# Attention and gated experts on one core: split gate broadcasts, q and k stacked through DRAM, squares on ScalarE and gate products on GpSimd

**Trace summary.** The page is one execution under the profiler, slowest core; times in us unless marked ns, Lnnn a source line. Parts: engine busy times, 40 slices in busy tenths (PEclk is TensorE's granted clock), DMA queues, the critical chain, the costliest instruction groups (busy, mean ns, idle before and its releaser), DMA issues.

```text
span 626.1 us, 5613 instructions
## 1 busy us (share of the span) xinstructions
PE 400.3 (64%) x1580; PEld 287.2 (46%) x1580; DVE 310.4 (50%) x552; ACT 203.9 (33%) x392; POOL 129.6 (21%) x117
## 2 busy tenths in 40 slices
PE   0526877688725646768985866672756566576664
PEld 0315554555514435546764654451444444454442
DVE  7779566663462332445653538532433434344343
ACT  3224325533503222244652523321232322323232
POOL 5164315120101010123221221210211212112121
PEclk9957567969657777778998976778878878778889
DMA  7792355142670121212322222222222222232221
GB/s 190 105 169 35 35 67 69 22 49 32 130 111 17 60 93 64 75 56 76 105 79 92 78 94 79 93 71 71 93 90 81 78 93 93 78 92 78 92 97 70
DMA packets 33952, 50.91 MB, mean 81 GB/s; under 512 B 3146, under 2 KB 15626, under 8 KB 33930
## 3 DMA queue, kind: packets, MB, share of 16 engines
q1 hardware_dynamic: 33930, 50.65, 33.1%
HBM read 39.16 MB, written 1.33 MB: 65 GB/s over the span
## 4 chain that ended last, share of the span: by engine, by line
DMA 30%; SPq 28%; PE 18%; DVE 11%; issue 7%; ACT 3%; POOL 1%; DVEq 0%; ACTq 0%; POOLq 0%
SPq L305 20%; DMA ex<-gates 17%; SPq L309 5%; DMA q_st<-nmax_lo 5%; DMA clip<-in_tiles 4%; DMA k_st<-qk_lo 3%; PE ps L1188 3%; PE ps L1243 3%; SPq L343 2%; DVE mx L867 2%; DVE scan L814 2%; DVE t_lo L1019 2%; DVE scan L1098 2%; SPq L351 2%; PE ps L1211 2%
## 5 line engine op out<-in xcount | busy, mean ns | idle before, releaser
L483 POOL TENSOR_TENSOR scan<-scan 128x512 f32<-128x512 f32 x68 | 72.8, 1071 | 372.9 <-ACT scan L647 361.0
L1321 PE MATMUL ps<-hid_hi,t_hi 128*128 128x512 f32 x136 | 71.0, 522 | 91.2 <-DVE t_lo L1019 91.2
L1103 DVE TENSOR_TENSOR qk_lo<-scan,qk_hi 128x512 fp32r<-128x512 f32 x68 | 70.4, 1036 | 70.3 <-ACT qk_hi L657 69.4
L1019 DVE TENSOR_TENSOR t_lo<-clip,t_hi 128x512 fp32r<-128x512 f32 x68 | 47.5, 699 | 102.8 <-ACT t_hi L637 102.7
L637 ACT ACTIVATE t_hi<-clip 128x512 fp32r<-128x512 f32 x68 | 42.6, 627 | 155.3 <-DMA clip<-in_tiles 140.4
L1321 PEld LDWEIGHTS ps<-hid_hi,t_hi 128*128 128x128 f32 x136 | 31.0, 228 | 117.6 <-DVE t_lo L1019 59.1
L1098 DVE TENSOR_TENSOR scan<-scan,ex 128x512 f32<-128x512 f32 x68 | 49.5, 728 | 64.6 <-DMA ex<-gates 42.9
L1211 PE MATMUL ps<-k_st,q_st 96*128 96x256 f32 x128 | 37.2, 384 | 61.5 <-DVE mx L867 53.8
L1332 PE MATMUL ps<-qk_hi,t_hi 128*128 128x512 f32 x136 | 64.3, 473 | 7.4 <-DVE qk_lo L1103 7.3
L1323 PE MATMUL ps<-hid_hi,t_lo 128*128 128x512 f32 x136 | 65.4, 481 | 0.0
L1322 PE MATMUL ps<-hid_lo,t_hi 128*128 128x512 f32 x136 | 64.7, 476 | 0.0
(11 more groups left out here) (123 smaller groups left out, 495.1 us busy)
## 6 DMA issues: line engine op xcount, KB each, us to landing
clip<-in_tiles SPq DMA_DIRECT2D x68, 256.0 KB, 14.6
ex<-gates SPq DMA_DIRECT2D x68, 256.0 KB
q_st<-qk_hi SPq DMA_DIRECT2D x16, 128.0 KB, 3.9
q_st<-qk_lo SPq DMA_DIRECT2D x16, 128.0 KB, 4.9
k_st<-qk_hi SPq DMA_DIRECT2D x16, 128.0 KB, 5.9
k_st<-qk_lo SPq DMA_DIRECT2D x16, 128.0 KB, 6.6
f_sb<-in_fT SPq DMA_DIRECT2D x4, 256.0 KB, 8.6
x_sb<-in_xT SPq DMA_DIRECT2D x4, 256.0 KB, 9.4
```

Source lines behind the costliest of these rows:

```text
L483: g.tensor_tensor(sq[:, k], relu[:, k], relu[:, k], ALU.mult).then_inc(sq_ready, 1)
L1103: TT(act_lo[:, k], act[:, k], act_hi[:, k].bitcast(F32), ALU.subtract).then_inc(act_lo_ready, 1)
L1321: mm(bank_h(bank), w_hi, x_hi, start=(c == 0), stop=False)
```

**Old kernel.**

- median time: 625.95 us
- profiled execution, its time / its span: 627.93 us / 626.1 us
- PE, VectorE, ScalarE, GpSimd busy: 64%, 50%, 33%, 21%
- mean granted TensorE clock: 0.793 of full speed
- DMA moved: 50.91 MB, mean 81 GB/s
- chain: SyncE issuing L305 (weights): 20%
- chain: transfers ex<-gates: 17%
- SyncE at L305 after 200 us, waiting for the weights' split: 148.8 us in 32 waits

**Reference program.**

```python
# x, f: (4, 256, 256)
r = bi_wkv(x, f, f, w, u, cond)                 # forward and backward scans over tokens, gated by sigmoid(x)
x = x + softmax_attention(r @ Wqkv.T + bqkv, heads=16, hd=16, scale=hd**0.5) @ Wproj.T + bproj
h = bi_wkv(x, f, f, w2, u2, cond)               # 1024 tokens of 256 channels
g = dense gates from a grouped top-k router     # 64 experts of width 64, 6 chosen for each token
a = relu(h @ w1[e].T) ** 2 * g[:, e]            # for every expert
x = x + sum_e(a @ w2[e]) + relu(h @ shared_up.T) ** 2 @ shared_down.T
```

**Modification.** The gate spread, one transfer with a pattern of 2 x 64 x 512, becomes two transfers of 64 x 512. In a dense unit the square moves from GpSimd to ScalarE and the product with the gates from VectorE to GpSimd. From batch 1 on, q and k go to DRAM in four stores a batch, and each stack is loaded from there in six transfers (before, eight from SBUF). The bias of v is projected once into the output bias, in place of a matmul a tile. Projections are spread over two slots, several jobs move to other slots, and the gap after the shared units grows from one slot to two.

```diff
-GAP = 1
+GAP = 2
...
+    qk_dram = nc.dram_tensor("qk_split", (2, B, KC, 2, HD, HB * S), F32, kind="Internal").ap()
...
             def load_spread(half, t, k):
-                sp.dma_start(spread[:, k], gates[t, :, half * HT:(half + 1) * HT].unsqueeze(1).broadcast_to([2, P // 2, HT])
-                             ).then_inc(ld_spread[k], 16)
+                for r in range(2):
+                    sp.dma_start(spread[r * (P // 2):(r + 1) * (P // 2), k],
+                                 gates[t, r, half * HT:(half + 1) * HT].unsqueeze(0).broadcast_to([P // 2, HT])
+                                 ).then_inc(ld_spread[k], 16)
...
+            def store_qk(b):
+                for w in range(2):
+                    for n, (part, ready) in enumerate(((qk_hi, qk_hi_ready), (qk_lo, qk_lo_ready))):
+                        sp.wait_ge(ready, 4 * b + 2 * w + 2)
+                        sp.dma_start(qk_dram[w, b, :, n].rearrange("t d (h s) -> (d h) t s", s=S),
+                                     part[:, w].bitcast(F32)).then_inc(st_qk[w], 16)
...
             def load_stack(b, half):
...
+                    if b > 0:
+                        sp.wait_ge(st_qk[w], 32 * b)
+                        src = qk_dram[w, b, half]
+                        width = STACK // (2, 4)[w]
+                        for r in range(0, STACK, width):
+                            rows = src.rearrange("n d s -> (n d) s") if w == 0 else src[r // (STACK // 2)]
+                            sp.dma_start((q_st, k_st)[w][r:r + width, n].rearrange("p h s -> p (h s)").bitcast(F32),
+                                         rows).then_inc(ld_stack[n], 16)
+                        continue
...
-            for s in range(HB - 1, HEAD + 1):
-                if s + 1 >= 2 * RING and s + 1 < HEAD:
-                    n = s + 1
+            for s in range(HB - 1, HEAD + 2):
+                n = s + RING + 2 - ENTRY - GAP
+                if 2 * RING <= n < HEAD:
                     next_raw(n, n % NT, n % RING)
-                n = s - 1
+                n = s + RING - ENTRY - GAP
...
# GpSimd
-            def square(n, k):
+            def gated(n, k, s, turns):
+                pool.wait_ge(sq_ready, n + 1)
+                pool.wait_ge(ld_spread[s], 32 * turns)
                 if not isinstance(n, int) or n >= 2:
-                    pool.wait_ge(act_ready, n - 1)
-                pool.wait_ge(relu_ready, n + 1)
-                g.tensor_tensor(sq[:, k], relu[:, k], relu[:, k], ALU.mult).then_inc(sq_ready, 1)
+                    pool.wait_ge(act_hi_ready, n - 1)
+                    pool.wait_ge(act_lo_ready, n - 1)
+                g.tensor_tensor(act[:, k], sq[:, k], spread[:, s], ALU.mult).then_inc(act_ready, 1)
...
# ScalarE, rectify
-                if not isinstance(n, int) or n >= 2:
-                    sc.wait_ge(sq_ready, n - 1)
                 bank = unit_bank(n) if isinstance(n, int) else k
                 a.activation(relu[:, k], bank_h(bank), ACT.Relu).then_inc(relu_ready, 1)
+                if not isinstance(n, int) or n >= 2:
+                    sc.wait_ge(act_ready, n - 1)
+                sc.wait_ge(relu_ready, n + 1)
+                a.activation(sq[:, k], relu[:, k], ACT.Square).then_inc(sq_ready, 1)
...
# VectorE, every unit
-            def gated(n, k, s, turns):
...
-                TT(act[:, k], sq[:, k], spread[:, s], ALU.mult).then_inc(act_ready, 1)
...
# TensorE
-            def project(b, name):
+            def project(b, name, t):
...
+            def project_bias():
+                pe.wait_ge(ld_wo, 32)
+                for t in range(KC):
+                    for c in range(KC):
+                        last = mm(ps[:, 4, S + t:S + t + 1], wo[:, c, t * P:(t + 1) * P], bvs[:, c:c + 1],
+                                  start=(c == 0 and t == 0), stop=(c == KC - 1), skip_group_check=True)
```

More of the change, by code:

```diff
@@ L81, in bass_adaln_attn_ffn @@
         gw = sb("gw", [P, KC, E])
-        bvb = sb("bvb", [P, C])
+        bias = sb("bias", [P, KC])
+        bvs = sb("bvs", [P, KC])
         gbb = sb("gbb", [P, E])
@@ L170, in bass_adaln_attn_ffn @@
         fill_ready, ld_fill = sem("fill_ready"), sem("ld_fill")
+        st_qk = [sem(f"st_qk{w}") for w in range(2)]
         ld_stack = [sem(f"ld_stack{n}") for n in range(SLOTS)]
@@ L178, in bass_adaln_attn_ffn @@
         pool_const, dve_const, ident_ready = sem("pool_const"), sem("dve_const"), sem("ident_ready")
+        ld_wo = sem("ld_wo")
+        bias_ready, bias_sum = sem("bias_ready"), sem("bias_sum")
         minus_ready, rest_ready = sem("minus_ready"), sem("rest_ready")
@@ L219, in bass_adaln_attn_ffn @@
         jobs = [("q", 0), ("k", 0), ("v", 0)]
[L220 to L226, removed]
+        jobs += [("q", 1), ("k", 1), ("m", 0, 0), ("v", 1), ("m", 0, 1)]
+        jobs += [("q", 2), ("k", 2), ("m", 1, 0), ("v", 2), ("ot", 0, 0), ("ot", 0, 1), ("m", 1, 1), ("oc", 0)]
+        jobs += [("proj", 0), ("q", 3), ("k", 3), ("m", 2, 0), ("ot", 1, 0), ("ot", 1, 1), ("gate", 0), ("oc", 1),
+                 ("proj", 1), ("v", 3), ("m", 2, 1)]
+        jobs += [("gate", 1), ("wt", 0), ("m", 3, 0), ("ot", 2, 0), ("ot", 2, 1), ("oc", 2), ("proj", 2), ("m", 3, 1), ("gate", 2)]
         jobs += [("ot", 3, 0), ("ot", 3, 1), ("oc", 3), ("proj", 3), ("gate", 3), ("wt", 1)]
@@ L258, in unit_bank, with stacked @@
             return n % 2 if n >= ALONE else 1
+        def stacked(b, half):
+            return 96 * turn(b, half) + (32 if slot(b, half) < 2 else 0)
         def unit_at(s):
@@ L271, in values_at @@
         def values_at(g):
-            return [n // 4 for n in range(3, H * B, 4) if head_slot(n) + 1 == g]
+            return [n // 4 for n in range(3, H * B, 4) if head_slot(n) + (2 if n in (H + 7,) or n == 7 else 1) == g]
         def tail_slot(b):
-            return head_slot(H * b + H - 1) + 2
+            return head_slot(H * b + H - 1) + (4, 3, 2, 2)[b]
         def tok(b):
@@ L296, in _ @@
             load_x(1)
-            sp.dma_start(bvb[:], bv.partition_broadcast(P)).then_inc(ld_w, 16)
+            sp.dma_start(wo[:], w_out).then_inc(ld_wo, 16)
+            sp.dma_start(bvs[:], bv.rearrange("(c p) -> p c", p=P), allow_slow_non_contiguous=True).then_inc(ld_wo, 16)
             sp.wait_ge(fill_ready, 2)
@@ L339, in load_stack @@
                 for w in range(2):
+                    if b > 0:
[7 more added lines that the diff above has]
+                        continue
                     for m, (part, ready) in enumerate(((qk_hi, qk_hi_ready), (qk_lo, qk_lo_ready))):
-                        sp.wait_ge(ready, 4 * b + 2 * w + half + 1)
+                        sp.wait_ge(ready, 2 * w + half + 1)
                         for role in ((m, m + 2), (2 * m, 2 * m + 1))[w]:
@@ L357, in _ @@
             load_x(2)
-            sp.dma_start(wo[:], w_out).then_inc(ld_w, 16)
             load_f(3)
@@ L365, in _ @@
             for b in range(B - 1):
+                store_qk(b + 1)
                 load_rows(b, 0)
@@ L487, in _ @@
                 if n is not None:
-                    square(n, n % 2)
+                    gated(n, n % 2, n % RING, n // RING + 1)
                 if s == tail_slot(2) - H * (B - 1) + 3:
@@ L492, in _ @@
                     split_hidden(2)
-            with pool.Fori(0, (UNITS - HEAD) // 2) as i:
-                for k in range(2):
-                    square(2 * i + HEAD + k, k)
+            with pool.Fori(0, (UNITS - 2 - HEAD) // RING) as i:
+                for k in range(RING):
+                    n = RING * i + HEAD + k
+                    gated(n, k % 2, (HEAD + k) % RING, i + (HEAD + k) // RING + 1)
+            for n in range(UNITS - 2, UNITS):
+                gated(n, n % 2, n % RING, n // RING + 1)
         @block.scalar
@@ L530, in evacuate_qk @@
             def evacuate_qk(b, w):
-                if b > 0:
+                if b == 1:
                     for half in range(KC):
-                        sc.wait_ge(ld_stack[slot(b - 1, half)], 128 * turn(b - 1, half))
+                        sc.wait_ge(ld_stack[slot(0, half)], stacked(0, half))
+                if b > 1:
+                    sc.wait_ge(st_qk[w], 32 * (b - 1))
                 job = ("qk"[w], b)
@@ L652, in round_act @@
                 if isinstance(n, int) and n == 0:
-                    for half in range(KC):
-                        sc.wait_ge(ld_stack[slot(B - 1, half)], 128 * turn(B - 1, half))
+                    for w in range(2):
+                        sc.wait_ge(st_qk[w], 32 * (B - 1))
                 if not isinstance(n, int) or n >= 2:
@@ L678, in _ @@
                     evacuate_rest(b + 1, 0)
-                if s == 4:
+                if s == (5, 5, 6)[b]:
                     evacuate_qk(b + 1, 1)
-                if s == 5:
+                if s == (6, 6, 7)[b]:
                     evacuate_rest(b + 1, 1)
-                if b == 2 and s == 5:
-                    gate_exp(0)
                 for m in values_at(g):
```

(89 more changed lines are left out.)

**Predicted.** The prediction took the gate spread, on two of sixteen DMA engines, as the limit of the dense units. From 626 us it took 116, 36 and 8 and added 5: 471 us, range 438 to 525.

**Outcome.** Faster: a run takes 26.0% less time than it did.

The changed kernel takes 462.59 us (461.66 to 463.75, 4 runs), the kernel before 625.4 us beside it: a ratio of 0.7396, 95% interval 0.7348 to 0.7445. The profiled span went from 626.1 to 460.6 us, the mean granted clock from 0.793 to 0.881.

The account below looks back on a forecast made before the run.

Parts of the forecast that it names:

- That units would then take 3.1 us: Dense expert units: with the gate spread split over all engines, a unit falls from about 6.0 to about 3.1 us.
- the price given for TensorE's twelve matmuls: TensorE in a dense unit: 12 matmuls at full clock, 2.8 us, the next limit after the spread.
- the sum had 116: After 352 us, attention over: some 44 units from 6.0 to 3.1 us, minus 128, with 12 given back.
- That moving the square to ScalarE and the product to GpSimd matters little in itself: Dense units: ScalarE 2.4 us, VectorE 1.7, GpSimd near 1.1, so the engine swap matters little in itself.
- That the round trip of q and k through DRAM and the wider gap cost 5 us: The q and k path through DRAM and the wider gap: perhaps 5 us added.
- That 24 units beside attention would give 36 us: From 200 to 352 us: 24 slots of 6.3 us become about 4.8, minus 36 us.
- That the wait of the row of maxima behind the spreads ends: Row of maxima queued behind gate spreads: its 14 us wait shrinks by about 8 us.
- That the clock holds: TensorE clock: denser work should hold it at 1.00; at half clock throughout, the time would be about 575 us.
- 3 us up to unit 0: Before the first dense unit: minus 8 us for the maxima wait, plus 5 for DRAM round trip and gap.

**Why the prediction was right in its time and wrong in three of its terms.**

The forecast was 471 us, range 438 to 525; 462.6 us was measured. The main cause of the outcome is the pattern of the gate spread, the transfer that copies two rows of gates to 64 partitions each for every unit (a unit is two experts times 512 tokens, 68 units in all). Put into the kernel before as the only edit, the split of the spread into two transfers took it from 624.9 to 463.4 us, as far as the whole change (462.6 us).

**That units would then take 3.1 us: nearly.** They took 3.3: the split products (the low part of the product with the gates, a VectorE pass) start at 383.19, 389.83 and 396.40 us, two units apart. With the square back on GpSimd and the product back on VectorE, or with the product alone back on VectorE, 21 split products fall in the 60 us window, 2.8 us each, which was the price given for TensorE's twelve matmuls. The forecast gave no reason for its 0.3 us above that price, so this near hit is partly luck. The 43 units from unit 24 on gained 120.3 us; the sum had 116.

**That moving the square to ScalarE and the product to GpSimd matters little in itself: wrong, and this is the first step that failed.** It costs some 18 us. With square and product put back the kernel took 444.4 us (ratio 0.7099 against 0.7396, intervals well apart). With only the product back on VectorE it took 442.3 us, and its split product fell from 1389 to 691 ns. So it is the product on GpSimd that costs, and not ScalarE's added pass alone. The forecast added up each engine's busy time and took the durations of before as fixed. The timeline of the changed kernel shows the two engines in each other's way. Its rows are the start of relu (L679), the product and the split product:

```profile
390.76 0.60 ACT L679 ACTIVATE scan<-ps 128x512 f32<-128x512 f32 x1 [0.45 <-PE ps L1362]
...
392.16 1.29 POOL L512 TENSOR_TENSOR scan<-scan,ex 128x512 f32<-128x512 f32 x1 [1.34 <-ACT scan L683]
...
392.64 1.37 DVE L1133 TENSOR_TENSOR qk_lo<-scan,qk_hi 128x512 fp32r<-128x512 f32 x1 [0.67 <-ACT qk_hi L693]
```

GpSimd's product ends at 393.45 us; VectorE's split product, which began 0.48 us after it, ends 0.56 us behind it. For an operation that takes 0.69 us with GpSimd still, that fits one that mostly stood until the other was through. The Trainium skill, "SBUF — State Buffer", sections "Who interferes with whom" and "Summary: rules for kernel authors", describes this: a VectorE instruction with two SBUF inputs contends with a GpSimd instruction that reads SBUF, and whoever comes second waits until the first is through. The row agrees to within 0.13 us. In the kernel before, GpSimd's square (1.06 us from 547.25) did the same to the split product (1.13 us from 547.72), but then TensorE's weight loads waited for it only 2.8 us between 400 and 600 us. Now TensorE waits for the split product ahead of the down matmuls, by the waits of the changed kernel between 300 and 440 us (total us, times, longest):

```profile
PEld ps L1371 <- DVE qk_lo L1133: 27.4, 33, 2.4
...
PE ps L1371 <- DVE qk_lo L1133: 15.1, 21, 1.9
```

The same two passes, relu and split product, with the product alone back on VectorE, and then with the square back on GpSimd too:

```profile
382.50 0.60 ACT L661 ACTIVATE scan<-ps 128x512 f32<-128x512 f32 x1 [0.46 <-PE ps L1356]
...
384.38 0.69 DVE L1124 TENSOR_TENSOR qk_lo<-scan,qk_hi 128x512 fp32r<-128x512 f32 x1 [0.93 <-ACT qk_hi L675]
```

```profile
382.70 0.60 ACT L676 ACTIVATE scan<-ps 128x512 f32<-128x512 f32 x1 [0.71 <-PE ps L1367]
...
383.85 1.11 DVE L1135 TENSOR_TENSOR qk_lo<-scan,qk_hi 128x512 fp32r<-128x512 f32 x1 [0.49 <-ACT qk_hi L686]
```

From the start of relu to the end of the split product that is 2.57 and 2.26 us, and in both kernels TensorE is busy 60.00 of 60 us in that stretch. In the changed kernel it is 3.25 to 3.48 us, and TensorE waits. The 0.9 us between 2.57 and 3.48 is the length of the split product, 1.60 in place of 0.69 us. That GpSimd also takes 1.30 us for a product that VectorE does in 0.69 is not the reason: ScalarE, which needs the product next, waited for it 0.9 us in all 68 units together (row L693 of the page after). The square on GpSimd costs TensorE nothing, because the split product beside it is shorter (1.12 us) and ScalarE has one pass less ahead of it. The product on GpSimd without the square on ScalarE was not run.

**That the round trip of q and k through DRAM and the wider gap cost 5 us: wrong in sign.** The round trip gains 12 us up to unit 0: with the stacks loaded from SBUF the changed kernel took 476.6 us in place of 462.6, and reached its first unit at 183.4 us in place of 171.4. In the kernel with the split alone the critical chain holds three loads of a k stack:

```profile
81.89 6.38 DMA k_st<-qk_lo
...
126.78 6.14 DMA k_st<-qk_lo
...
156.19 6.99 DMA k_st<-qk_lo
```

ScalarE may not write the next q and k until those loads have read the buffers. In the waits of the kernel before, between 60 and 190 us, that is a row of its own (total us, times, longest):

```profile
ACT qk_hi L538 <- DMA k_st<-qk_lo: 15.9, 2, 8.4
```

The changed kernel has no such wait up to its first unit, and with the stacks loaded from SBUF it came back (14.7 us in two waits). A store to DRAM lands in 2.1 us and lets the buffers go sooner, though the loads of k from there take 5.5 us:

```profile
k_st<-qk_split SPq DMA_DIRECT2D x24, 128.0 KB, 5.5
qk_split<-qk_hi SPq DMA_DIRECT2D x6, 256.0 KB, 2.1
```

The forecast priced the added latency and left out the wait on the buffer that it ends. The other 5 us or so by which the changed kernel is ahead of the split alone at unit 0 belong to the new slots, the gap and the bias together; no run took them apart.

**That 24 units beside attention would give 36 us: too much by 14.** They gave 22.1. The kernel with the split alone gained 28.6 there. Of the 6.5 us between them, 4.3 go with the square and product (with both put back this stretch took 130.8 us in place of 135.1); the rest of the change lost the other 2.2. Why even the split alone fell short of 36 stays open.

**That the wait of the row of maxima behind the spreads ends: right, small.** Its longest landing fell from 14.1 to 2.2 us. The split alone brought unit 0 forward by 5.5 us, where 8 was given. In the changed kernel the old spread put back did not delay unit 0 (170.5 against 171.4 us), so in the new order nothing of the gain up to unit 0 needs the quick spread.

**That the clock holds: right.** From 350 us on it is 1.00 (2.4 GHz). Before, the slow units left TensorE idle and the clock fell: TensorE was busy 0.28 of the 3 us from 557 us, and in the next 3 us, busy throughout, it was granted 0.50 (1.2 GHz):

```profile
560.00:563.00 3.00, 3.00 (x8) 2.32 (x9) 1.63 (x2) 0.00 (x0) 0.48 (x1) 0.50 0.45 124
```

The errors had opposite signs. The forecast gave 3 us up to unit 0, 36 for the 24 units beside attention and 116 behind them; the profiles give 22.7, 22.1 and 120.3. Missing 20 us in the first and having 14 too many in the second nearly cancelled, and a forecast near the time came out of it. A right total did not show that the parts were right.

**What to carry to other kernels.**

Read the floor of the DMA share: here a flat 0.13, with a queue that "works" for microseconds at each issue, came from one transfer that sat on two engines, and its outer dimension is the first thing to look at. Before giving VectorE's work to GpSimd, ask whether a VectorE pass over two SBUF tensors runs at the same moment and whether anything waits for it; busy shares of 50% and 21% did not tell that. Where a producer may not overwrite a buffer until slow transfers have read it, a quick store elsewhere can be worth its round trip.

**What was not expected of the hardware.**

- 256 KB spread from two rows moved at 43 GB/s over a unit of 6.05 us; the same bytes from a pattern with 128 outer rows landed in 3.5 us, with the weights' 256 KB moved in the same units.
- A spread on two engines also held the transfers issued after it: weights landed in 14.6 us, and in 2.9 us once it was gone, at nearly twice the traffic.
- VectorE's split product of 128x512 took 691 ns with GpSimd still, about 1115 beside GpSimd's square and 1389 on average in the kernel with GpSimd's product, where in the dense stretch it mostly took 1.36 to 1.60 us; GpSimd's own operation was 1.05 us as a square and 1.30 us as a product with a second tensor.
